# Only once-normalised tokens are transposed and projected; the second normalisation's factor per token is applied as projections leave PSUM

## The chip, the core and the metric
The kernel runs on one core of one Trainium2 chip. The metric is the device time of one execution in microseconds. TensorE (PE) multiplies, VectorE (DVE), ScalarE (ACT) and GpSimd (POOL) compute elementwise, and SyncE (SP) issues all data transfers of this kernel. Each engine works through its own queue in order; semaphores tie the queues together.

## The reference
Tokens X are (2, 2048, 512) in float32. They are normalised once, and the attention layer normalises them again; the feed-forward layer takes the tokens that were normalised once.
```python
xn = _layernorm(x, axis=-1)                    # (x - m) / sqrt(v + 1e-5)
# inside attention, X = xn:
mu = mean(X); var = mean((X - mu) ** 2)
Xn = (X - mu) * rsqrt(var + EPS) * ln_g + ln_b
Q = split_heads(Xn @ Wq + bq)                  # 16 heads of 32
K = split_heads(Xn @ Wk + bk)
V = split_heads(Xn @ Wv + bv)
s = softmax(causal(Q K^T / sqrt(32))) V  @ Wo + bo
g = silu(square(relu(xn @ tern(w_fc)^T)) @ tern(w_proj)^T)
x = x + s * g
```

## The kernel before
There are two blocks, one after the other. The front block (`front_block`) normalises, transposes and projects the tokens and writes queries, keys, values and transposed tokens to DRAM. The second block (`attend_block`) does attention and feed-forward; the diff does not touch it.

The front works through eight groups (`GROUPS`) of 512 tokens. For a group, VectorE takes mean and variance (`statistics`) and writes the once-normalised tokens `xn` (`normalise`); GpSimd computes the two powers (`spread`, `spread_again`) and the twice-normalised tokens `xn2 = xn * r2`, with r2 one factor per token. Mean zero after the first normalisation makes the second one a pure scaling per token. A **unit** is one tile of 128 tokens: TensorE transposes it in four pieces into one of four PSUM banks `tps`, ScalarE copies it out in float16 (`head`), and VectorE subtracts that from the bank to get the float16 remainder (`tail`). There are units of two kinds, "f" from `xn` (`f_head`, `f_tail`, for feed-forward) and "a" from `xn2` (`a_head`, `a_tail`, for the projections).

A group has twelve projection **items** (`PJ_PER`): 0 to 3 queries, 4 to 7 keys, 8 to 11 values. An item is twelve matmuls of 512 columns (head by head, tail by head, head by tail of tokens and weights) into one of four PSUM banks `pjs`. Queries and keys stand with the tokens along the free dimension, values with the tokens on partitions. A q/k item leaves as `qk32` (ScalarE, scale and bias), `qk_head` (GpSimd) and `qk_tail` (VectorE), each in a ring of four, and SyncE stores both halves. A value item leaves by one ScalarE copy `v32`.

The order of everything is written out by hand and is the same list for all engines: `turns_after(g, i)` says which turns on the `tps` banks follow item i of group g: units of the next group, ternary weight tiles ("w"), whole maxima of the weights ("g"), sums, and scores for row maxima ("r"). `AFTER` is the first item after which a unit of the next group stands. A turn waits until the turn four before it has been read out of its bank. VectorE's other work hangs on the same (g, i): the comparisons `above` and `below` over `w_fc` stand in group 1, those over `w_proj` in group 3 at items 4 and 6, and TensorE's ternary transposes of `w_proj` begin after item 8 of group 3. ScalarE takes the absolute sum of each of the two weights, in group 1 after item 4 and in group 2 after item 11. SyncE loads `w_proj` at the start of group 2.

Of the kernel before, what the change touches and what calls it, by code (L numbers as in the profile page):

```python
# [119 lines left out]
AFTER = 2  # L120
# [24 lines left out]
def turns_after(g, i):  # L145
# [3 lines left out]
    if g == 0:  # L149
# [37 lines left out]
def front_block(nc, x, ins, qk_dram, v_dram, xf_dram, kept):  # L187
# [5 lines left out]
    with ExitStack() as ctx:  # L193
# [29 lines left out]
        xn2 = sb("xn2", [P, JT, D], F32)  # L223
        st6, mv = sb("st6", [P, JT, 6], F32), sb("mv", [P, JT, 2], F32)
        var1, r1, var1_r, var2, var2_eps, r2 = (sb(n, [P, JT], F32) for n in ("var1", "r1", "var1_r", "var2", "var2_eps", "r2"))
        f_head, f_tail = sb("f_head", [P, 2, KT, G], F16), sb("f_tail", [P, 2, KT, G], F16)
        a_head, a_tail = sb("a_head", [P, 2, KT, G], F16), sb("a_tail", [P, 2, KT, G], F16)
        qk32 = sb("qk32", [P, RING, G], F32)
# [20 lines left out]
        s_xn, s_xn2 = sem("s_xn"), sem("s_xn2")  # L249
# [3 lines left out]
        s_pj, s_pa, s_ph, s_pt = sem("s_pj"), sem("s_pa"), sem("s_ph"), sem("s_pt")  # L253

        with nc.Block() as block:  # L255
            @block.sync
            def _(sp):
# [21 lines left out]
                load_w(V, wv)  # L279
                load_x(1)  # L280
                load_w(O, wo)
                sp.dma_start(bo_row[:], bo.rearrange("(a n) -> a n", a=1).to_broadcast([P, D])).then_inc(ld_bo, 16)
                for g in range(GROUPS):
# [6 lines left out]
                    for i in range(QK_PER):  # L290
# [9 lines left out]
                        if (g, i) == (GROUPS - 1, 2):  # L300
# [4 lines left out]
                            load_quad_keys(sp, qk_dram, 0, slice(2 * G, S), kb[:, 0, :, 2 * G:S], ld_rest)  # L305
                        if (g, i) == (0, 6):
# [10 lines left out]
                    for j in range(JT):  # L317
                        sp.wait_ge(s_pa, PJ_PER * g + QK_PER + j + 1)
# [17 lines left out]
            def _(pool):  # L336
# [20 lines left out]
                def spread_again(g):  # L357
                    pool.wait_ge(s_vare, g + 1)
                    nc.gpsimd.tensor_tensor(r2[:], var2_eps[:], kept["half"][:], ALU.pow).then_inc(s_r2, 1)
# [9 lines left out]
                for g in range(GROUPS):  # L369
# [20 lines left out]
                    if g == 0:  # L390
                        spread_again(1)
# [1097 lines left out]
```

## Time and profile before

| | us |
|---|---|
| median of 3 runs | 1676.13 (1676.07 to 1677.85) |
| the profiled execution | 1675.66 |
| its span, first to last instruction | 1673.9 |
| TensorE busy in the span | 1605.2 (96%) |
| GpSimd, VectorE, ScalarE busy | 1082.3, 1106.6, 937.5 |
| mean granted clock of TensorE | 0.983 of full speed |

The profiled execution is one run with the profiler on; its span leaves out what lies before the first and behind the last instruction. Busy times are sums over stages with different limits, so a share of the span says little of one stage: for that the trace is read by stretch, by wait and in order of time.

### The profile page before, as it was taken

To read this page: it belongs to the slowest core of one execution; us is meant where nothing else is said; L and a number is where in the kernel's file an instruction comes from. 1 tells how busy PE (TensorE), PEld (TensorE's weight loads), DVE (VectorE), ACT (ScalarE), POOL (GpSimd) and SP (SyncE) were. 2 spreads that over 40 slices of the span, in tenths; PEclk is the share of its full clock that TensorE was granted. 3 is DMA by queue.
4 is the path that set the end of the run, shared out by engine and by line. 5 is a ranking of instruction groups with operands and counts; after the bars stand their busy time and mean duration, and the time that the engine had idled before them with its cause. 6 is when DMAs were issued, how large, how long until landed. Compare 5 with 4: busy or idle time off the path is not lost.

```text
span 1673.9 us, 29031 instructions
## 1 busy us (share of the span) xinstructions
PE 1605.2 (96%) x10929; PEld 741.9 (44%) x10929; DVE 1106.6 (66%) x2441; ACT 937.5 (56%) x1941; POOL 1082.3 (65%) x587
## 2 busy tenths in 40 slices
PE   6889998989999999999999999999999999998986
PEld 4545554434344444434444444444444434343432
DVE  6565545559777877877787777767776777675112
ACT  4344442326575766667576766656575656574630
POOL 2223335104884889488578948795878587797956
PEclk9999999989999999999999999999999999999998
DMA  5435463351103111211311032123213412202225
GB/s 200 159 106 202 142 188 107 123 165 42 36 14 102 36 30 45 71 42 33 101 36 34 22 93 92 62 67 111 79 42 93 114 52 67 93 22 70 77 85 186
DMA packets 118595, 143.97 MB, mean 86 GB/s; under 512 B 8612, under 2 KB 84408, under 8 KB 118456
## 3 DMA queue, kind: packets, MB, share of 16 engines
q1 hardware_dynamic: 118456, 142.12, 27.3%
q8 instruction: 87, 1.43, 0.4%
q14 instruction: 52, 0.43, 0.1%
HBM read 84.16 MB, written 57.67 MB: 85 GB/s over the span
## 4 chain that ended last, share of the span: by engine, by line
PE 58%; POOL 16%; issue 2%; DVE 2%; DMA 1%; ACT 0%; SPq 0%; POOLq 0%; ACTq 0%
POOL acc L1330 13%; PE o_ps L1136 12%; PE mx_ps L106 11%; PE st_ps L1100 11%; PE ff_ps L1201 7%; PE ff_ps L1185 6%; PE mx_ps L1154 5%; PE mx_ps L1170 3%; PE st_ps L1103 2%; PE mx_ps L1150 1%; DVE mx L116 1%; POOL o L1341 1%; POOL s_tl L1336 1%; DMA gt<-gate 1%; POOL y L1350 1%
## 5 line engine op out<-in xcount | busy, mean ns | idle before, releaser
L1262 ACT ACTIVATE w<-st_ps 128x512 f32<-128x512 f32 (+1 forms) x1152 | 595.9, 572 | 391.9 <-PE st_ps L1100 221.6
L1330 POOL TENSOR_TENSOR acc<-acc,w 128x2048 f32<-128x2048 f32 x136 | 616.1, 4530 | 5.0
L116 DVE TENSOR_REDUCE mx<-mx_ps 128x1 f32<-128x512 f32 x752 | 502.4, 685 | 132.7 <-PE mx_ps L106 124.8
L106 PE MATMUL mx_ps<-kb,qc 96*128 96x512 f16 (+2 forms) x1232 | 422.9, 352 | 6.5 <-PEq L255 5.2
L1100 PE MATMUL st_ps<-qc,kb 98*128 98x512 f16 (+3 forms) x1280 | 354.5, 350 | 11.7 <-ACT w L1262 11.5
L1136 PE MATMUL o_ps<-w,vq 128*32 128x512 f32 (+3 forms) x2560 | 294.9, 542 | 0.0
L114 DVE CUSTOM_DVE_ANT_0 mx_ps<-mx_ps,mask_qk 128x128 f32<-128x128 f32 x480 | 235.5, 494 | 55.1 <-PE mx_ps L106 52.4
L1336 POOL TENSOR_TENSOR s_tl<-q,s_hd 128x256 f16<-128x256 f32 x160 | 107.2, 671 | 229.8 <-ACT s_hd L1291 229.7
L106 PEld LDWEIGHTS mx_ps<-kb,qc 96*128 96x128 f16 x1232 | 117.6, 97 | 217.1 <-DVE mx L116 68.7
L1100 PEld LDWEIGHTS st_ps<-qc,kb 98*128 98x128 f16 x1280 | 118.2, 98 | 165.3 <-ACT w L1262 95.7
L1185 PE MATMUL ff_ps<-xf,fc_T 128*128 128x256 f16 x1280 | 189.9, 273 | 0.0
L1185 PEld LDWEIGHTS ff_ps<-xf,fc_T 128*128 128x128 f16 x1280 | 123.4, 98 | 54.9 <-issue 1.1
L1330 POOL TENSOR_TENSOR acc<-w 128x2048 f32<-128x2048 f32 x24 | 108.8, 4533 | 54.8 <-PE mx_ps L1154 44.2
L389 POOL TENSOR_SCALAR qk_head<-qk 128x512 f16<-128x512 f32 x64 | 45.1, 710 | 140.5 <-ACT qk L452 128.0
L1201 PE MATMUL ff_ps<-proj_T,s_hd 128*128 128x512 f16 x320 | 121.6, 380 | 5.0 <-POOL s_tl L1336 5.0
L1201 PE MATMUL ff_ps<-proj_T,s_tl 128*128 128x512 f16 x320 | 121.2, 379 | 0.0
L452 ACT ACTIVATE qk<-pjs,qk_bias,unscale 128x512 f32<-128x512 f32 x64 | 49.6, 777 | 126.6 <-PE pjs L747 126.6
L1404 DVE RECIPROCAL den<-den 128x128 f32<-128x128 f32 x128 | 118.4, 937 | 0.0
L544 DVE TENSOR_TENSOR qk_tail<-qk,qk_head 128x512 f16<-128x512 f32 x64 | 46.7, 733 | 94.6 <-POOL qk_head L389 94.5
L1136 PEld LDWEIGHTS o_ps<-w,vq 128*32 128x32 f32 x2560 | 53.8, 108 | 102.5 <-issue 84.2
L1103 PE MATMUL st_ps<-mask_kq,identb 128*128 128x128 bf16 x512 | 96.8, 221 | 0.0
L1411 DVE SCALAR_TENSOR_TENSOR y<-mx_ps,out_scale,out_bias 128x512 f32<-128x512 f32 x32 | 23.9, 748 | 109.4 <-PE mx_ps L1170 98.7
(143 smaller groups left out, 1897.0 us busy)
## 6 DMA issues: line engine op xcount, KB each, us to landing
xin<-in_L_attn_X SPq DMA_DIRECT2D x8, 1024.0 KB, 6.6
qk_split<-qk_head SPq DMA_DIRECT2D x64, 128.0 KB
qk_split<-qk_tail SPq DMA_DIRECT2D x64, 128.0 KB
v_split<-v SPq DMA_DIRECT2D x32, 256.0 KB, 3.8
qc<-qk_split SPq DMA_DIRECT2D x32, 256.0 KB, 4.0
vq<-v_split SPq DMA_DIRECT2D x16, 512.0 KB, 6.1
xf<-xf_split SPq DMA_DIRECT2D x16, 512.0 KB, 3.6
gate<-g SPq DMA_DIRECT2D x32, 256.0 KB, 2.1
```

The lines of the kernel that those rows point to most:

```text
L106: return nc.tensor.matmul(bank[:, 0:w], q[0:96, h, i * P:(i + 1) * P], k[0:96, h, 0:w], start=True, stop=True)
L114: return nc.vector.tensor_tensor_reduce(bank[:, 0:w], bank[:, 0:w], kept["mask_qk"][:, G - w:G], 1.0, -BIG, ALU.add, ALU.max, mx[:, k % 2, ...
L116: return nc.vector.tensor_reduce(mx[:, k % 2, c, JT * h + i:JT * h + i + 1], bank[:, 0:w], AX.X, ALU.max)
L1100: last = nc.tensor.matmul(to, kb[0:98, u % 2, h, key * P:(key + 1) * P], qc[0:98, k % Q_RING, h, q0:G], start=True, stop=not diagonal)
L1103: last = nc.tensor.matmul(to[:, 0:P], kept["identb"][:], kept["mask_kq"][:], start=False, stop=True)
L1136: last = nc.tensor.matmul(o_ps[d, q0:G], vq[:, key, d], w32[:, n % W_RING, h, at:at + G - q0], start=(key == 0), stop=(key == JT * g + JT ...
L1185: last = nc.tensor.matmul(ff_ps[:, 0:FT], kept["fc_T"][:, k, m * P:(m + 1) * P], xf[:, t, k], start=(k == 0 and t == 0), stop=(k == KT - 1 ...
L1201: last = nc.tensor.matmul(ff_ps[:], w[:, m, t * P:(t + 1) * P], kept["proj_T"][:, m], start=(m == 0 and w is s_hd), stop=(m == HT - 1 and ...
L1262: nc.scalar.activation(w32[:, n % W_RING, h, 0:cols], st_ps[:, (HQ * n + h) % 3, 0:cols], ACT.Exp, scale=SCALE).then_inc(s_exp, 1)
L1330: nc.gpsimd.tensor_tensor(acc[:], first[:], w32[:, n % W_RING], ALU.add).then_inc(s_add, 1)
L1336: nc.gpsimd.tensor_tensor(s_tl[:, m], q32[:, m % 2], s_hd[:, m], ALU.subtract).then_inc(s_sl, 1)
L1404: nc.vector.reciprocal(den[:, k % 2, c], den[:, k % 2, c]).then_inc(s_rec, 1)
```

## The change
Units of kind "a" and `xn2` go. All projections now take `f_head` and `f_tail`, so what reaches PSUM lacks the factor r2 of its token. It is applied on the way out. For values the token is the partition, and ScalarE scales by `r2_v` (r2 times the constant of before). For queries and keys the token is the column, so the factor is needed as a row over all partitions: SyncE stores r2 (512 numbers of 4 bytes from 128 partitions) to DRAM and loads it back as a row broadcast to 128 partitions (`r2_row`), for each group, at items 4 and 6 of the group before. VectorE then evacuates each q/k item with scale and row (`qk_wide`), ScalarE adds the bias twice (`qk32` and `qk_head`), and GpSimd computes `qk_tail`. ScalarE now waits for the landed store of the slot (`st_qk`), which before only GpSimd did. Units stand after items 4 to 7 (`AFTER = 4`), those of group 1 after items 8 to 11 of group 0, and group 1 is normalised after item 3.

```diff
-AFTER = 2
+AFTER = 4
 def group_units(g):
-    if g == 0:
-        return [("x", 0, "a", j) for j in range(JT)] + [("x", 0, "f", j) for j in range(JT)]
-    return [("x", g, part, j) for j in range(JT) for part in ("f", "a")]
+    return [("x", g, j) for j in range(JT)]
...
-        if 4 <= i < 8:
-            turns.append(group_units(0)[i])
         if i >= 8:
-            turns += group_units(1)[2 * (i - 8):2 * (i - 7)]
-    elif g + 1 < GROUPS and 0 <= i - AFTER < 2 * JT:
+            turns.append(group_units(1)[i - 8])
+    elif g + 1 < GROUPS and 0 <= i - AFTER < JT:
...
+                def store_second_scale(g):
+                    sp.wait_ge(s_r2, g + 1)
+                    sp.dma_start(r2_dram[g].rearrange("(j p) -> p j", p=P), r2[:, g % 2], allow_slow_non_contiguous=True).then_inc(st_r2, 16)
+
+                def load_second_scale(g):
+                    sp.wait_ge(st_r2, 16 * (g + 1))
+                    if g >= 2:
+                        sp.wait_ge(s_pa, QK_PER * (g - 1))
+                    sp.dma_start(r2_row[:, g % 2], r2_dram[g].rearrange("(a n) -> a n", a=1).to_broadcast([P, G])).then_inc(ld_r2, 16)
...
+                        if i == 4 and g + 1 < GROUPS:
+                            store_second_scale(g + 1)
+                        if i == 6 and g + 1 < GROUPS:
+                            load_second_scale(g + 1)
...
 # GpSimd
-                    for j in range(JT):
-                        pool.wait_ge(s_xn, JT * g + j + 1)
-                        if g:
-                            pool.wait_ge(s_tp, AT["x", g - 1, "a", j] + 1)
-                        nc.gpsimd.tensor_scalar(xn2[:, j], xn[:, j], r2[:, j:j + 1], 1.0, ALU.mult, ALU.mult).then_inc(s_xn2, 1)
+                    nc.gpsimd.tensor_scalar(r2_v[:, g % 2], r2[:, g % 2], V_SHIFT, 1.0, ALU.mult, ALU.mult).then_inc(s_r2v, 1)
...
-                        nc.gpsimd.tensor_scalar(qk_head[:, i % RING], qk32[:, i % RING], 1.0, 0.0, ALU.mult, ALU.add).then_inc(s_ph, 1)
+                        nc.gpsimd.tensor_tensor(qk_tail[:, i % RING], qk32[:, i % RING], qk_head[:, i % RING], ALU.subtract).then_inc(s_pt, 1)
...
 # ScalarE
+                            act.wait_ge(s_pa, n + 1)
                             if n >= RING:
                                 act.wait_ge(s_pt, n + 1 - RING)
+                                act.wait_ge(st_qk[i % RING], 32 * (n // RING))
-                            nc.scalar.activation(qk32[:, i % RING], pjs[:, i % RING], ACT.Identity, scale=kept["unscale"][:, m:m + 1],
-                                                 bias=qk_bias[:, m, mt:mt + 1]).then_inc(s_pa, 1)
+                            nc.scalar.activation(qk32[:, i % RING], qk_wide[:, i % RING], ACT.Identity,
+                                                 bias=qk_bias[:, m, mt:mt + 1])
+                            nc.scalar.activation(qk_head[:, i % RING], qk_wide[:, i % RING], ACT.Identity,
+                                                 bias=qk_bias[:, m, mt:mt + 1]).then_inc(s_ph, 1)
...
 # VectorE
+                def evacuate(g, i):
+
+                    n = QK_PER * g + i
+                    dve.wait_ge(s_pj, PJ_PER * g + i + 1)
+                    if i == 0:
+                        dve.wait_ge(ld_r2, 16 * (g + 1))
+                    if n >= RING:
+                        dve.wait_ge(s_ph, n + 1 - RING)
+                    m = i // KT
+                    nc.vector.scalar_tensor_tensor(qk_wide[:, i % RING], pjs[:, i % RING], kept["unscale"][:, m:m + 1], r2_row[:, g % 2],
+                                                   ALU.mult, ALU.mult).then_inc(s_pa, 1)
...
                         if (g, i) == (0, 3):
                             statistics(1)
+                            normalise(1)
...
-                        if (g, i) == (0, 7):
-                            normalise(1)
```

How the order moves, on TensorE at the end of group 0. Before, from item 8 (the matmuls with `s_wh` among their waits) on, two units follow each item:
```order
L747 MATMUL pjs<-w_head,a_head 128x512 [waits s_wh,s_pa]
L747 MATMUL pjs<-w_head,a_head 128x512 [waits s_wh] x3
L747 MATMUL pjs<-w_head,a_tail 128x512 x4
L747 MATMUL pjs<-w_tail,a_head 128x512 [waits s_wt] x4
L685 MATMUL tps<-ident,xn 128x128 [waits s_tr,s_xn]
L685 MATMUL tps<-ident,xn 128x128 x3
L685 MATMUL tps<-ident,xn 128x128 [waits s_tt,s_xn2]
L685 MATMUL tps<-ident,xn 128x128 x3
L747 MATMUL pjs<-w_head,a_head 128x512 [waits s_pa]
L747 MATMUL pjs<-w_head,a_head 128x512 x3
```
Now the item is followed by one unit, which waits for `xn` alone, and the next item:
```order
L769 MATMUL pjs<-w_head,f_head 128x512 [waits s_wh,s_pa]
L769 MATMUL pjs<-w_head,f_head 128x512 [waits s_wh] x3
L769 MATMUL pjs<-w_head,f_tail 128x512 x4
L769 MATMUL pjs<-w_tail,f_head 128x512 [waits s_wt] x4
L703 MATMUL tps<-ident,xn 128x128 [waits s_tr,s_xn]
L703 MATMUL tps<-ident,xn 128x128 x3
L769 MATMUL pjs<-w_head,f_head 128x512 [waits s_pa]
L769 MATMUL pjs<-w_head,f_head 128x512 x3
L769 MATMUL pjs<-w_head,f_tail 128x512 x4
```
On VectorE in group 3, from the threshold of `w_proj` (`thr`) to behind the second comparison. Before:
```order
L559 TENSOR_SCALAR thr<-amean 128x1 [waits s_tr]
L561 TENSOR_SCALAR minus_thr<-thr 128x1 [waits s_small]
L544 TENSOR_TENSOR qk_tail<-qk,qk_head 128x512 [waits s_ph,s_small]
L551 TENSOR_TENSOR f_tail<-tps,f_head 128x4x128 [waits s_th]
L566 TENSOR_SCALAR qc<-kb,thr 128x5120 [waits s_asum]
L544 TENSOR_TENSOR qk_tail<-qk,qk_head 128x512 [waits s_ph]
L551 TENSOR_TENSOR a_tail<-tps,a_head 128x4x128 [waits s_th]
L544 TENSOR_TENSOR qk_tail<-qk,qk_head 128x512 [waits s_ph]
L551 TENSOR_TENSOR f_tail<-tps,f_head 128x4x128 [waits s_th]
L569 TENSOR_SCALAR qc<-kb,minus_thr 128x5120
L544 TENSOR_TENSOR qk_tail<-qk,qk_head 128x512 [waits s_ph]
```
Now:
```order
L579 TENSOR_SCALAR thr<-amean 128x1 [waits s_tr]
L581 TENSOR_SCALAR minus_thr<-thr 128x1 [waits s_small]
L564 SCALAR_TENSOR_TENSOR qk_wide<-pjs,unscale,r_row 128x512 [waits s_ph,s_pj,s_small]
L571 TENSOR_TENSOR f_tail<-tps,f_head 128x4x128 [waits s_th]
L586 TENSOR_SCALAR qc<-kb,thr 128x5120 [waits s_asum]
L564 SCALAR_TENSOR_TENSOR qk_wide<-pjs,unscale,r_row 128x512 [waits s_ph,s_pj]
L571 TENSOR_TENSOR f_tail<-tps,f_head 128x4x128 [waits s_th]
L564 SCALAR_TENSOR_TENSOR qk_wide<-pjs,unscale,r_row 128x512 [waits s_ph,s_pj]
L571 TENSOR_TENSOR f_tail<-tps,f_head 128x4x128 [waits s_th]
L589 TENSOR_SCALAR qc<-kb,minus_thr 128x5120
L564 SCALAR_TENSOR_TENSOR qk_wide<-pjs,unscale,r_row 128x512 [waits s_ph,s_pj]
L571 TENSOR_TENSOR f_tail<-tps,f_head 128x4x128 [waits s_th]
```
Between the two comparisons stood two `qk_tail` and two unit tails; now two evacuations of `pjs`, each followed by a unit's tail, stand there. On ScalarE in group 2, items 4 and 5, with the unit's head and the ternary copy. Before:
```order
L452 ACTIVATE qk<-pjs,qk_bias,unscale 128x512 [waits s_pt,s_pj]
L412 ACTIVATE a_head<-tps 128x4x128 [waits s_tp]
L433 ACTIVATE fc_T<-tps 128x4x128 [waits s_tp]
L452 ACTIVATE qk<-pjs,qk_bias,unscale 128x512 [waits s_pt,s_pj]
L412 ACTIVATE f_head<-tps 128x4x128 [waits st_xf1,s_tp]
L433 ACTIVATE fc_T<-tps 128x4x128 [waits s_tp]
```
Now the unit's head stands behind two instructions that wait for the evacuation (`s_pa`) and for the landed store (`st_qk0`, `st_qk1`):
```order
L461 ACTIVATE qk<-qk_wide,qk_bias 128x512 [waits st_qk0,s_pt,s_pa]
L463 ACTIVATE qk_head<-qk_wide,qk_bias 128x512
L421 ACTIVATE f_head<-tps 128x4x128 [waits st_xf1,s_tp]
L442 ACTIVATE fc_T<-tps 128x4x128 [waits s_tp]
L461 ACTIVATE qk<-qk_wide,qk_bias 128x512 [waits st_qk1,s_pt,s_pa]
L463 ACTIVATE qk_head<-qk_wide,qk_bias 128x512
L421 ACTIVATE f_head<-tps 128x4x128 [waits st_xf1,s_tp]
L442 ACTIVATE fc_T<-tps 128x4x128 [waits s_tp]
```

## Rows read from the trace of the kernel before
**Rows 1.** Busy time by stretch: length, then each engine's busy us (instructions)
```profile
24.20:356.80 332.60, 315.75 (x1682) 165.58 (x1682) 182.68 (x385) 125.81 (x195) 94.69 (x114) 0.97 0.44 141
```
**Rows 2.** TensorE's waits, 0 to 375 us: total, times, longest us
```profile
PE tps L700 <- DVE peak L504: 7.2, 1, 7.2
...
PE tps L106 <- DVE mx L114: 3.6, 1, 3.6
PE tps L685 <- POOL xn L365: 3.2, 2, 2.0
PE tps L685 <- DVE xn L492: 1.5, 1, 1.5
...
PE tps L685 <- DVE f_tail L551: 0.6, 1, 0.6
```
**Rows 3.** Groups of instructions, busy us and mean ns, front and whole kernel
```profile
L685 PE MATMUL tps<-ident,xn 128*128 128x128 f32 x256 | 40.3, 285 | 6.4 <-POOL xn L365 3.2 <-DVE xn L492 1.5 <-DVE a_tail L551 1.2
...
L452 ACT ACTIVATE qk<-pjs,qk_bias,unscale 128x512 f32<-128x512 f32 x64 | 49.6, 777 | 126.6 <-PE pjs L747 126.6
...
L412 ACT ACTIVATE f_head<-tps 128x512 f16<-128x512 f32 x32 | 18.9, 589 | 2.0 <-PE tps L685 2.0
...
L551 DVE TENSOR_TENSOR f_tail<-tps,f_head 128x512 f16<-128x512 f32 x32 | 21.9, 684 | 13.4 <-ACT f_head L412 13.4
...
L404 ACT ACTIVATE w_head<-qc,scale 128x512 f16<-128x512 f32 x12 | 7.7, 710 | 3.5 <-DVE unscale L520 3.5
...
L1411 DVE SCALAR_TENSOR_TENSOR y<-mx_ps,out_scale,out_bias 128x512 f32<-128x512 f32 x32 | 23.9, 748 | 109.4 <-PE mx_ps L1170 98.7
...
L1336 POOL TENSOR_TENSOR s_tl<-q,s_hd 128x256 f16<-128x256 f32 x160 | 107.2, 671 | 229.8 <-ACT s_hd L1291 229.7
```
**Rows 4.** TensorE in order of time, group 0 to 1: start, us
```profile
60.84 1.03 PE L747 MATMUL pjs<-w_tail,a_head 128*128 128x512 f16 x4
...
66.95 1.91 PE L747 MATMUL pjs<-w_head,a_head 128*128 128x512 f16 x4
...
70.53 1.04 PE L685 MATMUL tps<-ident,xn 128*128 128x128 f32 x8
...
79.38 1.02 PE L747 MATMUL pjs<-a_head,w_head 128*128 128x512 f16 x4 [0.88 <-ACT a_head L412]
```
**Rows 5.** VectorE and TensorE in order of time, around the wait for peak
```profile
79.98 2.46 DVE L478 BATCH_NORM_STATS2 st<-xin 128x6 f32<-128x512 f32 x4
...
90.03 1.09 DVE L544 TENSOR_TENSOR qk_tail<-qk,qk_head 128x512 f16<-128x512 f32 x1 [3.45 <-POOL qk_head L389]
...
94.98 0.48 PE L700 MATMUL tps<-ident,peak 128*128 128x128 f32 x1 [7.24 <-DVE peak L504]
```
**Rows 6.** TensorE in order of time, group 6 after its wait
```profile
290.99 1.91 PE L747 MATMUL pjs<-a_head,w_head 128*128 128x512 f16 x4
...
294.32 1.03 PE L747 MATMUL pjs<-a_head,w_tail 128*128 128x512 f16 x4
```
**Rows 7.** VectorE and TensorE in order of time, group 3, items 6 to 8
```profile
186.92 2.88 DVE L569 TENSOR_SCALAR qc<-kb,minus_thr 128x5120 f16<-128x5120 f32 x1
...
187.46 1.03 PE L747 MATMUL pjs<-w_head,a_head 128*128 128x512 f16 x4
...
190.05 0.60 PE L685 MATMUL tps<-ident,xn 128*128 128x128 f32 x4
...
190.49 0.22 PE L717 MATMUL tps<-ident,qc 128*128 128x128 f16 x1
```
**Rows 8.** TensorE and GpSimd in order of time, group 2
```profile
124.18 1.03 PE L747 MATMUL pjs<-a_head,w_head 128*128 128x512 f16 x4
...
144.21 0.62 POOL L389 TENSOR_SCALAR qk_head<-qk 128x512 f16<-128x512 f32 x1 [5.42 <-DMA qk_split<-qk_tail]
```
**Rows 9.** The transfer queue of the page; issues, KB each, us to landing
```profile
q1 hardware_dynamic: 118456, 142.12, 27.3%
...
qc<-m_rows SPq DMA_DIRECT2D x64, 4.0 KB, 1.7
```

More of the change, by code:

```diff
@@ L279, in _ @@
                 load_w(V, wv)
+                store_second_scale(0)
                 load_x(1)
+                load_second_scale(0)
                 load_w(O, wo)
@@ L374, in _ @@
                         n = QK_PER * g + i
-                        if g == 0 and i == 4:
+                        if g == 0 and i == 3:
                             spread(1)
+                            spread_again(1)
                         if g == GROUPS - 3:
@@ L406, in head @@
                 def head(unit):
-                    _, g, part, j = unit
+                    _, g, j = unit
                     act.wait_ge(s_tp, AT[unit] + 1)
-                    if part == "f" and g >= 2:
+                    if g >= 2:
                         act.wait_ge(st_xf[g % 2], 64 * (g // 2))
-                    dst = f_head if part == "f" else a_head
-                    nc.scalar.activation(dst[:, g % 2, :, P * j:P * (j + 1)],
+                    nc.scalar.activation(f_head[:, g % 2, :, P * j:P * (j + 1)],
                                          tps[:, AT[unit] % RING].rearrange("p (k n) -> p k n", k=KT), ACT.Copy).then_inc(s_th, 1)
@@ L540, in split_rows @@
                     nc.vector.scalar_tensor_tensor(m_rows[:, k, 1], rows, -1.0 / 256, m_rows[:, k, 0], ALU.mult, ALU.subtract).then_inc(s_tr, 1)
-                def qk_split(g, i):
-                    dve.wait_ge(s_ph, QK_PER * g + i + 1)
-                    nc.vector.tensor_tensor(qk_tail[:, i % RING], qk32[:, i % RING], qk_head[:, i % RING], ALU.subtract).then_inc(s_pt, 1)
+                def evacuate(g, i):
[8 more added lines that the diff above has]
+                                                   ALU.mult, ALU.mult).then_inc(s_pa, 1)
                 def tail(unit):
-                    _, g, part, j = unit
+                    _, g, j = unit
                     dve.wait_ge(s_th, UNIT[unit] + 1)
-                    hi, lo = (f_head, f_tail) if part == "f" else (a_head, a_tail)
                     c = slice(P * j, P * (j + 1))
-                    nc.vector.tensor_tensor(lo[:, g % 2, :, c], tps[:, AT[unit] % RING].rearrange("p (k n) -> p k n", k=KT),
-                                            hi[:, g % 2, :, c], ALU.subtract).then_inc(s_tt, 1)
+                    nc.vector.tensor_tensor(f_tail[:, g % 2, :, c], tps[:, AT[unit] % RING].rearrange("p (k n) -> p k n", k=KT),
+                                            f_head[:, g % 2, :, c], ALU.subtract).then_inc(s_tt, 1)
                 def threshold(c):
@@ L679, in transpose_unit @@
                 def transpose_unit(unit):
-                    _, g, part, j = unit
-                    pe.wait_ge(s_xn if part == "f" else s_xn2, JT * g + j + 1)
+                    _, g, j = unit
+                    pe.wait_ge(s_xn, JT * g + j + 1)
                     bank = turn(unit)
-                    src = xn if part == "f" else xn2
                     for k in range(KT):
-                        last = nc.tensor.transpose(bank[:, k * P:(k + 1) * P], src[:, j, k * P:(k + 1) * P], kept["ident32"][:])
+                        last = nc.tensor.transpose(bank[:, k * P:(k + 1) * P], xn[:, j, k * P:(k + 1) * P], kept["ident32"][:])
                     last.then_inc(s_tp, 1)
@@ L730, in item @@
                     if I >= RING:
-                        pe.wait_ge(s_pa, I + 1 - RING)
+                        old, oi = divmod(I - RING, PJ_PER)
+                        if oi < QK_PER:
+                            pe.wait_ge(s_pa, QK_PER * old + oi + 1)
+                        else:
+                            pe.wait_ge(s_va, JT * old + oi - QK_PER + 1)
                     m, mt = divmod(i, KT)
-                    a_units = max(UNIT[t] for t in group_units(g) if t[2] == "a") + 1
+                    units = UNIT["x", g, JT - 1] + 1
                     if i == 0:
-                        pe.wait_ge(s_th, a_units)
+                        pe.wait_ge(s_th, units)
                     ws = slice(mt * P, (mt + 1) * P)
@@ L738, in item @@
                         if i == 0 and part == 1:
-                            pe.wait_ge(s_tt, a_units)
+                            pe.wait_ge(s_tt, units)
                         for k in range(KT):
@@ L744, in item @@
                                 pe.wait_ge(s_wt, m * KT + k + 1)
-                            a, w = a_tail if part == 1 else a_head, w_tail if part == 2 else w_head
+                            a, w = f_tail if part == 1 else f_head, w_tail if part == 2 else w_head
                             pair = (w[:, m, k, ws], a[:, u, k]) if m < V else (a[:, u, k, ws], w[:, m, k])
```

46 lines of the change are left out of this document (24 added, 22 removed).

## The prediction
> **What bounds the kernel now.** I read the busy time of each engine by stretch first. The projections of the front block run from 24.2 to 356.8 us, and in that stretch TensorE is busy 315.75 of 332.60 us, VectorE 182.68, ScalarE 125.81, GpSimd 94.69 [rows 1]. So the front goes at TensorE's pace, and the change lies wholly in it. The second block is the same code on the same data, and I carry it over unchanged. The list of what TensorE waited for in the front comes next [rows 2]: 7.2 us once for `peak`, 3.6 us once for a masked maximum, 3.2 and 1.5 us for the two normalised tokens, 0.6 us for an `f_tail`. A few more are each 1.2 us or less. The rest of the front is TensorE's own work, of which the change removes 32 of 64 transposed units (four transposes each; 256 transposes in the row, [rows 3]).
>
> **What is removed.** One unit starts at 190.05 and what follows it at 190.49: 0.44 us [rows 7]. TensorE does nothing else then, so 32 x 0.437 = **14.0 us** gained; what one of them took beyond that after a wait is counted below. The copies that fed them (ScalarE 0.59, VectorE 0.68 us a unit [rows 3], and GpSimd's `xn2`) lay beside TensorE.
>
> **Waits that go, group 0 to 1.** Before, TensorE finished item 8 of group 0 at 60.84 + 0.86 = 61.7 (0.86 is a third of a full-clock item) and began item 9 at 66.95 [rows 4]: 5.25 us for two units (0.87), the waits of 1.5 and 2.0 on `xn` and `xn2`, and 0.9 us of slower transposes and handing over. VectorE normalised group 1 after item 7, GpSimd made `xn2` after item 7 too. Now both stand at item 3, and VectorE is through some 10 us before TensorE asks; there is no `xn2`. Item 9 also ran at the half clock after the waits: 66.95 to 70.53, 3.58 us against 2.59 for the full-clock item 187.46 to 190.05 [rows 7]. Together 3.5 + 0.9 + 1.0 = **5.4 us**. The short wait for the last copy before group 1 stays.
>
> **The `peak` wait.** TensorE meets it after three items of group 1 and a unit, at 79.38 + 7.8 + 0.44, and is released at 94.98 [rows 4, 5]. VectorE began the statistics of group 2 at 79.98, then normalised, then sat 3.45 us behind GpSimd [rows 5], which was making `xn2`; two tails and the whole maximum followed. Now VectorE needs only `pjs` there, long finished: 3.45 us of wait and about 0.3 us of a slowed pair of tails go. 15.0 - 3.75 + 0.5 = 11.8 us after the start of group 1, against 7.8 us of TensorE: a wait of 4.0 us stays of 7.2, **3.3 us** gained with the rounding of the handoffs.
>
> **Group 6.** The 3.6 us wait on a maximum [rows 2] comes from VectorE standing behind GpSimd's `xn2` and `qk_head` while the ring of four `tps` banks fills with units placed at items 2 and 3. Both causes go (units begin at item 4, and VectorE evacuates without GpSimd). After the wait eight matmuls took 290.99 to 294.32, 3.33 us, against 1.73 at full clock [rows 6]: 1.6 us more. Against this VectorE now has 0.75 (evacuation) + 0.68 (tail) + 0.5 to 1.3 us (one or two maxima) an item, with ScalarE's turn in its middle, and I find one wait of 0.7 us for a bank at items 5 to 6. 3.6 + 1.6 - 0.7 = **4.5 us**.
>
> **What is added, and the new chain.** Each q/k item was: ScalarE from PSUM 0.78 us [rows 3], then GpSimd, then VectorE, whose part delayed nobody upstream. Now it is VectorE from PSUM with a row operand (no such row in the front; the second block's same form, `y<-mx_ps`, 0.75 us), ScalarE twice from SBUF (nearest the `w_head` row, 0.71 us; I bound it by the two PSUM forms, 0.59 and 0.78), GpSimd a subtraction (`s_tl` has 0.67 us for 256 columns, so at most 1.34 for 512; I take 1.2) [rows 3]. For items 4 to 7, VectorE's evacuation releases ScalarE's two, ScalarE then copies the unit's head, VectorE subtracts its tail, and only then, because its queue is in order, evacuates the next item. That cycle is 0.78 + 1.28 + 0.60 + 0.64 = 3.3 us; TensorE asks for one each 2.59 + 0.44 = 3.03. The lag of 0.3 us an item lasts four items, and TensorE wants an evacuation only four items later (10 us), a bank two units later. So it is hidden, unless a long operation falls into it. I find two places.
>
> Group 3: VectorE's two comparisons over `w_proj` (2.88 us each) stand at items 4 and 6, and TensorE's ternary transposes begin after item 8. Before, the second comparison began at 186.92, ended at 189.80, and TensorE used it at 190.49 [rows 7]: 0.7 us to spare. Now from the end of item 4: first cycle 3.5, comparison 2.8, two cycles 6.6, comparison 2.9, together 15.8 us; TensorE arrives after four items and four units, 12.1 us. A new wait of 3.6 us, and by group 6's row a half clock behind it, 1.6 us: **5.1 us lost**.
>
> Group 2: GpSimd stood 5.42 us for the store of item 0, queued behind the `w_proj` load, until 144.21, 20.0 us after the group's first projection at 124.18 [rows 8]. TensorE did not care. Now ScalarE itself waits for that store at item 4, with the unit's head and a ternary copy behind it. Tail of the unit at 20.0 + 1.3 + 0.6 + 0.8 = 22.7; TensorE wants that bank after 7 items and 7 units, 21.2. 1.4 us, where 0.6 stood [rows 2]: **0.8 us lost**. In the other groups the stores have about 3 us to spare: from the end of an item 0.8 + 1.3 + 1.2 us of work, 1.1 of issue and some 4 of landing, against the 11.3 us (four items and an evacuation) until ScalarE asks for the same slot.
>
> **The scale's way through DRAM.** Eight stores of 512 single numbers and eight loads of 128 rows. Queue 1 moved 118456 packets in 27.3% of 16 engines' 1673.9 us: 62 ns a packet [rows 9]. 32 packets an engine are 2.0 us, with `m_rows`' landing of 1.7 us [rows 9] 3.7 us. SyncE reaches the load two items (5.2 us or more) after the store: hidden; were it not, four value items still lie between SyncE's next stores and the ScalarE instructions that wait for them. Before the first evacuation TensorE has four banks in hand too. Cost 0; bounds 0 and, on one engine, the slow rival below.
> The Trainium skill speaks against this transfer: "DMA: Bandwidth & Descriptors", Specifications, says that below 512 bytes the engines read, modify and write. Were a packet twice 62 ns for it, the landing would be 5.7 us, at the edge of the two items, and the sum would stay the same. No row here shows a 4-byte store.
>
> **Sum.** 14.0 + 5.4 + 3.3 + 4.5 - 5.1 - 0.8 = 21.3 us. The profiled execution took 1675.66 (span 1673.9 and 1.8 around it): 1654.4. The median of the runs is 0.5 above it, so **1655 us**.
>
> **Rivals.**
> The VectorE-ScalarE cycle sets the pace (0.18). For it: the ScalarE instructions could cost the 0.78 of the PSUM form, making 3.4 us, and the maxima of groups 5 and 6 make cycles of over 4. Against it: four items of PSUM in hand. If in five groups three items each waited 0.3 to 1.0 us, 4.5 to 15 us come back: 1659 to 1669.
> The new wait in group 3 does not arise or is short (0.10): the cycle would have to be a third shorter. 1654.8 - 5.1 = 1650.
> Waiting for landed stores moves from GpSimd to ScalarE in more groups than one (0.05): each group with it as in group 2, with a clock loss, 2 to 3 us over six groups: 1667 to 1672.
> Slower (0.03): the 4-byte store goes out on one engine. 512 x 62 ns = 32 us of landing; SyncE stands at item 6 for 27 us, the stores of items 6 and 7 come that much later, and ScalarE misses them at item 2 of the next group by some 8 us: over seven groups 56 us less 21, 1710. It decides from a landing of about 27 us (3 us a group).
> The Trainium skill, same page, "Why a DMA increments its semaphore by 16 and not by 1", has the number of engines follow from the slowest dimension of both sides, 128 here, which gives 16; that is this rival's opposite, and leaves the sum as it is.
> No change (0.02): the waits above together at 18 to 24 us, by no single mechanism.
>
> **The numbers.** The forecast has 0.62 and alone spans 1651 to 1659 (ScalarE 0.59 or 0.78 moves it by 1 to 3 us, the clock after either large wait by 1.6). The range takes in the case of 1650 and most of the first rival: 1649 to 1664. A run of this kernel tells 0.2% (3.4 us) from no change. Faster 0.95, same 0.02, slower 0.03.
>
> **What would show it.** Right: 32 units of transposes; no wait between items 8 and 9 of group 0; about 4 us at `peak`; no wait over 1 us in group 6; a wait of 3 to 4 us before the first `proj` ternary transposes, with the half clock after it; `qk_wide` at 0.75 us; a landing of the scale store below 6 us; the second block as long as now. Wrong: several waits of TensorE on `f_tail` or `qk_wide` in every group, ScalarE idle on stores in groups 3 to 7, or a second block that is longer.

## The result, and the profile after

The changed kernel took 1683.97 us (median of 6 runs, 1682.42 to 1687.18), the kernel before 1677.57 (6 runs, 1676.07 to 1678.72). The ratio is 1.004 with a 95% interval of 1.0027 to 1.0053: the change costs 6.4 us, where 21 us of gain were forecast. The profiled execution took 1682.42 us with a span of 1680.6.

The stretches first, in the columns of [rows 1]. The front is taken from 24.20 to its end; the second row begins 1.0 us ahead of the second block's first matmul.

```profile
24.20:364.20 340.00, 308.40 (x1553) 152.70 (x1550) 163.00 (x352) 146.09 (x227) 105.52 (x93) 0.94 0.51 153
368.60:1680.60 1312.00, 1277.34 (x9198) 565.90 (x9198) 912.07 (x2026) 799.80 (x1728) 979.57 (x449) 0.99 0.23 68
```

The front is 7.4 us longer than in [rows 1], although TensorE is busy 7.35 us less in it and has 129 instruction records fewer (32 units of four transposes are 128); the engine stands for 31.6 us where it stood for 16.85, and the granted clock fell from 0.97 to 0.94. The second block's first matmul, before and now:

```profile
361.99 1.12 PE L106 MATMUL mx_ps<-kb,qc 96*128 96x512 f16 x3 [5.18 <-PEq L255]
```

```profile
369.61 1.12 PE L106 MATMUL mx_ps<-kb,qc 96*128 96x512 f16 x3 [5.28 <-PEq L251]
```

It starts 7.6 us later, and from there to the end the block takes 1311.0 us where it took 1311.9. So the whole loss lies where the change is. The 32 units are gone, but TensorE's busy time falls by less than the 14.0 us forecast for them: the projections' own matmuls are busy 312.4 us where it was 306.1, at the lower clock.

What TensorE waited for from 0 to 375 us answers to [rows 2]:

```profile
PE tps L703 <- DVE f_tail L571: 10.5, 3, 4.7
...
PE tps L106 <- DVE f_tail L571: 8.4, 4, 5.6
...
PE tps L718 <- DVE peak L517: 4.8, 2, 3.8
...
PE pjs L769 <- DVE qk_wide L564: 3.4, 1, 3.4
PE tps L735 <- DVE qc L589: 3.4, 1, 3.4
```

`f_tail` is 18.9 us in seven waits, and 1.2 us more ahead of a ternary transpose. Before it was 0.6 us [rows 2] and one wait of 1.0 that those rows leave out, with 1.2 us for an `a_tail`. It is not VectorE's load: its groups of instructions, and those of ScalarE and GpSimd, come out as forecast (mean ns behind the busy us, then what the engine waited for ahead of them).

```profile
L401 POOL TENSOR_TENSOR qk_tail<-qk,qk_head 128x512 f16<-128x512 f32 x64 | 74.0, 1156 | 171.5 <-ACT qk_head L463 170.5 <-POOL kb L396 0.4
L564 DVE SCALAR_TENSOR_TENSOR qk_wide<-pjs,unscale,r_row 128x512 f32<-128x512 f32 x64 | 47.5, 746 | 46.1 <-PE pjs L769 44.2 <-DMA r_row<-second_scale 1.8
L461 ACT ACTIVATE qk<-qk_wide,qk_bias 128x512 f32<-128x512 f32 x64 | 46.0, 719 | 153.5 <-DVE qk_wide L564 101.2 <-DMA qk_split<-qk_tail 52.2
```

The number to see is the last one of the third row: ScalarE stood 52.2 us for `qk_split<-qk_tail`, the landed store of a slot that it wants to write again (10 waits, the longest 8.6 us). The evacuation waited 1.8 us once for the landed row of scales.

How such a wait comes about can be followed in groups 4 and 5. SyncE's queue in order of time: start, how long the issue took, what was issued.

```profile
222.33 0.50 SPq L265 DMA_DIRECT2D second_scale<-r  x1
...
227.72 2.01 SPq L325 DMA_DIRECT2D qk_split<-qk_head  x1
229.77 3.31 SPq L325 DMA_DIRECT2D qk_split<-qk_tail  x1
233.80 0.34 SPq L271 DMA_DIRECT2D r_row<-second_scale  x1
...
241.94 5.54 SPq L331 DMA_DIRECT2D v_split<-v  x4
...
254.03 0.72 SPq L325 DMA_DIRECT2D qk_split<-qk_head  x1
...
264.19 1.24 SPq L265 DMA_DIRECT2D second_scale<-r  x1
...
266.74 6.92 SPq L325 DMA_DIRECT2D qk_split<-qk_tail  x1
```

An unhindered issue of a store takes 0.50 to 0.54 us, as the first two behind the scale store of 222.33 still do. The next two take 2.01 and 3.31, and behind the one of 264.19 one takes 6.92. From 90 us on, 12 issues of these stores take over 2 us; in the kernel before none does. SyncE is late from there on. ScalarE, in the same columns (in brackets its idle time before, and the releaser):

```profile
245.01 0.72 ACT L461 ACTIVATE qk<-qk_wide,qk_bias 128x512 f32<-128x512 f32 x1 [2.69 <-DVE qk_wide L564]
...
262.71 0.72 ACT L461 ACTIVATE qk<-qk_wide,qk_bias 128x512 f32<-128x512 f32 x1 [8.60 <-DMA qk_split<-qk_tail]
...
274.89 0.72 ACT L461 ACTIVATE qk<-qk_wide,qk_bias 128x512 f32<-128x512 f32 x1 [6.92 <-DMA qk_split<-qk_tail]
```

Item 0 of group 5 is ready for its store at 245.01 + 0.7 + 0.7 and GpSimd's 1.16, about 247.6; SyncE reaches it at 254.03. ScalarE then stands at item 4 until 262.71 for that store, with the unit's head behind it in its queue, VectorE's tail behind the head, and TensorE's bank behind the tail. TensorE waited 4.62 us at 265.40 and 5.59 us at 277.48, both on `f_tail`.

The list of issues (KB each, median us to landing) has the stores of the scale:

```profile
second_scale<-r SPq DMA_DIRECT2D x8, 2.0 KB, 12.7
```

For the landing of the 2 KB 3.7 us were forecast; it took 12.7.

### The profile page after: what moved, and what is told of

Read it like the earlier page. It is cut to its first block, busy times and chain, and to the rows that moved or that the text cites. A ratio compares the mean times of both kernels' runs of the same rounds, so it can differ in the third digit from the quotient of the medians.

```text
span 1680.6 us, 28762 instructions
## 1 busy us (share of the span) xinstructions
PE 1597.6 (95%) x10801; PEld 729.1 (43%) x10801; DVE 1087.0 (65%) x2409; ACT 957.6 (57%) x1973; POOL 1090.8 (65%) x563
## 2 busy tenths in 40 slices
DMA packets 123971, 146.08 MB, mean 87 GB/s; under 512 B 12964, under 2 KB 88760, under 8 KB 123832
## 3 DMA queue, kind: packets, MB, share of 16 engines
q1 hardware_dynamic: 123832, 144.24, 28.4%
## 4 chain that ended last, share of the span: by engine, by line
PE 58%; POOL 16%; issue 2%; DVE 2%; DMA 1%; ACT 0%; SPq 0%; POOLq 0%; ACTq 0%
POOL acc L1352 13%; PE o_ps L1158 12%; PE mx_ps L106 11%; PE st_ps L1122 11%; PE ff_ps L1223 7%; PE ff_ps L1207 6%; PE mx_ps L1176 5%; PE mx_ps L1192 3%; PE st_ps L1125 2%; PE mx_ps L1172 1%; DVE mx L116 1%; POOL o L1363 1%; POOL s_tl L1358 1%; DMA gt<-gate 1%; POOL y L1372 1%
## 5 line engine op out<-in xcount | busy, mean ns | idle before, releaser
L1122 PE MATMUL st_ps<-qc,kb 98*128 98x512 f16 (+3 forms) x1280 | 354.8, 351 | 11.9 <-ACT w L1284 11.7
L401 POOL TENSOR_TENSOR qk_tail<-qk,qk_head 128x512 f16<-128x512 f32 x64 | 74.0, 1156 | 171.5 <-ACT qk_head L463 170.5
L461 ACT ACTIVATE qk<-qk_wide,qk_bias 128x512 f32<-128x512 f32 x64 | 46.0, 719 | 153.5 <-DVE qk_wide L564 101.2
L1304 ACT ACTIVATE r<-ff_ps 128x256 f32<-128x256 f32 x160 | 61.4, 384 | 55.8 <-PE ff_ps L1207 55.6
```

Source lines behind the costliest of these rows:

```text
L1122: last = nc.tensor.matmul(to, kb[0:98, u % 2, h, key * P:(key + 1) * P], qc[0:98, k % Q_RING, h, q0:G], start=True, stop=not diagonal)
```

## The experiments

Three mechanisms stood against each other. S: the scatter of 512 elements of 4 bytes holds up what is issued behind it. W: ScalarE's wait for the landed store is the loss by itself, with four slots and the large transfers at a group's start. C: the cycle of VectorE and ScalarE, the forecast's own first rival. And, for S, whether it is the store, the load back, the number of elements or the order in one queue. Each was timed beside the kernel before (1677.57 us beside the change, 1677.99 beside e1 to e4, 1676.11 beside e5 to e8). A ratio is known to 0.12 to 0.16%, 2 to 2.7 us.

| kernel | median us | ratio to before, 95% |
|---|---|---|
| the change | 1683.97 | 1.0040 (1.0027 to 1.0053) |
| e1_no_scale | 1659.4 | 0.9891 (0.9875 to 0.9907) |
| e2_slots8 | 1666.64 | 0.9932 (0.9920 to 0.9944) |
| e3_both | 1650.99 | 0.9843 (0.9830 to 0.9856) |
| e4_before_scatter | 1695.82 | 1.0108 (1.0093 to 1.0123) |
| e5_store_only | 1682.19 | 1.0031 (1.0020 to 1.0043) |
| e6_rows16 | 1668.09 | 0.9939 (0.9925 to 0.9952) |
| e7_slots8_rows16 | 1655.84 | 0.9871 (0.9856 to 0.9886) |
| e8_act_queue | 1696.9 | 1.0114 (1.0098 to 1.0129) |

**Without the scale's way, e1_no_scale.** Stores and loads of the scale go for groups 1 to 7, seven of eight, and with them GpSimd's wait for a landed scale. Every group is scaled with group 0's row, so the kernel leaves out that part of the computation.

```
-                        if i == 4 and g + 1 < GROUPS:
-                            store_second_scale(g + 1)
-                        if i == 6 and g + 1 < GROUPS:
-                            load_second_scale(g + 1)
...
-                        dve.wait_ge(ld_r2, 16 * (g + 1))
+                        dve.wait_ge(ld_r2, 16)
...
-    ... kept["unscale"][:, m:m + 1], r2_row[:, g % 2],
+    ... kept["unscale"][:, m:m + 1], r2_row[:, 0],
```

> The changed kernel without the way of the second scale through DRAM for groups 1 to 7 (no store of 4-byte elements, no load back; every group's projections are scaled with the row of group 0, so this part of the result is wrong). Theory S (the scatter of 512 elements of 4 bytes holds up the stores of heads and tails behind it, ScalarE waits for them): ScalarE's waits for landed stores fall from 52 us to the few that stand at the start of a group (5 us of (1,4) and the like), PE's waits for f_tail go from 18.9 us to some 5, and the time is about 1660 us. Theory W (the landed-store wait itself is the loss: four slots, and at each group's start the stores of v, xf and the load of x, 3 MB, stand ahead in the queue, as the 8.6 us wait of item (5,4) began before the scatter was issued): the waits at items (g,4) stay, those at (g,6) shorten, and the time is 1672 to 1680 us. Theory C (the cycle DVE, ScalarE, DVE alone costs it): no change, 1680 or more.

Measured 1659.4 us: 24.6 us less than the change by the medians, 0.0149 of before by the ratios. S's number, nearly, though the four runs lie between 1655.5 and 1662.6. The waits, of TensorE and of ScalarE (us in total, times, longest):

```profile
PE tps L713 <- DVE peak L512: 4.8, 2, 3.8
...
PE tps L106 <- DVE f_tail L566: 3.7, 3, 2.5
PE tps L730 <- DVE qc L584: 3.4, 1, 3.4
PE tps L698 <- DVE f_tail L566: 3.4, 2, 2.2
```

```profile
ACT qk L456 <- DMA qk_split<-qk_tail: 9.6, 3, 3.7
```

ScalarE's waits for landed stores fall from 52.2 to 9.6 us, TensorE's on `f_tail` from 18.9 to 7.1. From 90 us on, no issue of a store takes over 2 us. The two waits that the forecast had placed, for `peak` and for `qc`, are the same as in the change. The same place in group 5 shows the lateness handed on: first SyncE, then ScalarE at items 0 and 4.

```profile
222.31 5.39 SPq L327 DMA_DIRECT2D v_split<-v  x4
...
233.88 0.71 SPq L321 DMA_DIRECT2D qk_split<-qk_head  x1
```

```profile
229.90 0.72 ACT L456 ACTIVATE qk<-qk_wide,qk_bias 128x512 f32<-128x512 f32 x1 [2.69 <-DVE qk_wide L559]
...
242.36 0.72 ACT L456 ACTIVATE qk<-qk_wide,qk_bias 128x512 f32<-128x512 f32 x1 [3.36 <-DMA qk_split<-qk_tail]
```

Here SyncE begins the stores of `v` 7.6 us ahead of ScalarE's item 0 (222.31 and 229.90); in the change it was 3.1 us (241.94 and 245.01). The two hindered issues behind group 4's scatter took 5.3 - 1.0 = 4.3 us more than usual, nearly the whole difference of 4.5. Other issues behind it were a little longer too, so this is a match of sizes and no proof. It suggests that item (5,4)'s wait, which begins before group 5's own scatter, comes in good part from group 4's: 8.60 us there, 3.36 here. What remains here is as theory W has it: the stores of `v` and `xf` and the load of `x` stand ahead at each group's start.

**Eight slots, e2_slots8.** `qk_head` and `qk_tail` get eight buffers and eight semaphores.

```
-    qk_head, qk_tail = sb("qk_head", [P, RING, G], F16), sb("qk_tail", [P, RING, G], F16)
+    qk_head, qk_tail = sb("qk_head", [P, SLOTS, G], F16), sb("qk_tail", [P, SLOTS, G], F16)
...
-                                act.wait_ge(st_qk[i % RING], 32 * (n // RING))
+                            if n >= SLOTS:
+                                act.wait_ge(st_qk[i % SLOTS], 32 * (n // SLOTS))
```

> The changed kernel with eight slots instead of four for qk_head and qk_tail (eight semaphores for their stores), the scatter kept. ScalarE then waits for a store issued eight items earlier. Theories S and W both say that the waits for landed stores go and that the time is 1657 to 1664 us; S says that a wait of SP for the landed scatter stays, without cost. Theory C: 1680 or more, with PE's waits for f_tail still there.

Measured 1666.64 us, 17.3 us less than the change, but 2.6 us over what S and W allowed. ScalarE has no wait for a landed store any more, and TensorE's on `f_tail` are 1.8 us. A part of the scatter's price is left all the same. Two waits show where most of it went. The first is for the scale itself: VectorE's evacuations of group 3 begin late.

```profile
154.75 0.34 SPq L272 DMA_DIRECT2D r_row<-second_scale  x1
```

```profile
160.01 2.73 DVE L566 SCALAR_TENSOR_TENSOR qk_wide<-pjs,unscale,r_row 128x512 f32<-128x512 f32 x4 [16.07 <-issue]
```

```profile
PE pjs L771 <- DVE qk_wide L566: 4.5, 1, 4.5
```

The profile names no releaser for the 16.07 us. The row's load was issued 5.3 us ahead of their end, and such loads land in 5.2 to 7.0 us here, so it is very likely what VectorE waited for. SyncE was late with it because it stood for the landed scatter and its issues were hindered; the banks in hand did not cover that, and TensorE waited 4.5 us. The expectation had this wait of SyncE without cost. The second is at the end of the front:

```profile
PE mx_ps L106 <- PEq L252: 10.3, 1, 10.3
```

```profile
338.86 2.84 SPq L332 DMA_DIRECT2D v_split<-v  x4
341.75 2.66 SPq L338 DMA_DIRECT2D qc<-m_rows  x4
```

The first `mx_ps` of the second block comes at 349.25 after an idle stretch of 10.28 us, where it was 5.2 us in the other kernels: SyncE is so late that it issues the last stores at 338.86 and the rows of maxima at 341.75, and the second block begins behind them.

**Both, e3_both.** The two edits above together.

> Both edits at once: eight slots, and no second scale through DRAM for groups 1 to 7 (their projections get the scale of group 0, so this part of the result is wrong). S and W: about 1656 us, the forecast of 1655 plus what was not foreseen; within 3 us of eight slots alone. If the scatter cost something that more slots don't hide (PE or DVE slowed, SP late with x), eight slots alone is slower than this by more than 3 us. Theory C: 1680 or more.

Measured 1650.99 us, the fastest of all. Eight slots alone are 15.6 us slower than this, far more than 3: the scatter costs 15.6 us that more slots do not hide, and the two waits above make 4.5 + 5.1 = 9.6 of them. And C falls: with the cycle of VectorE and ScalarE as it was, TensorE waits 1.8 us for `f_tail`.

```profile
PE tps L732 <- DVE qc L586: 3.4, 1, 3.4
...
PE tps L700 <- DVE f_tail L568: 1.2, 1, 1.2
...
PE tps L106 <- DVE f_tail L568: 0.6, 2, 0.4
```

More slots are worth 17.3 us with the scatter and 8.4 us without.

**The scatter in the kernel before, e4_before_scatter.**

```
+                def store_second_scale(g):
...
+                    sp.dma_start(r2_dram[g].rearrange("(j p) -> p j", p=P), kept["half"][:], allow_slow_non_contiguous=True).then_inc(st_r2, 16)
...
+                        if i == 4 and g + 1 < GROUPS:
+                            store_second_scale(g + 1)
+                        if i == 6 and g + 1 < GROUPS:
+                            load_second_scale(g + 1)
```

Group 0's store and load are added at the start.

> The kernel before the change with the same 8 scatters (512 elements of 4 bytes) and 8 broadcast loads added at the same places of SP's queue; what they move is a constant and is not used. In it GpSimd waits for the landed stores, with no unit's head behind it, and PE waits only for ScalarE's evacuation. Theory S with the slots as the link: within 0.2% of before, 1676 to 1679 us, since nothing that PE waits for stands behind the store wait. If the scatter slows the kernel whatever waits for it (DMA engines, SP late with x or the weights): 1684 or more. Theory W: no change, 1676 to 1679 us.

Measured 1695.82 us, 17.8 us above before. The theory that the link is ScalarE's new wait alone falls with this: nothing of the change is in this kernel but the transfers, which here are all eight. GpSimd waits for landed stores 43.7 us in 13 waits, where it was 11.7 in 4, and that reaches TensorE through VectorE, whose `qk_tail` stands in front of the unit's tail:

```profile
272.63 0.62 POOL L409 TENSOR_SCALAR qk_head<-qk 128x512 f16<-128x512 f32 x1 [3.51 <-DMA qk_split<-qk_tail]
```

```profile
273.28 0.69 DVE L564 TENSOR_TENSOR qk_tail<-qk,qk_head 128x512 f16<-128x512 f32 x1 [4.69 <-POOL qk_head L409]
273.89 0.68 DVE L571 TENSOR_TENSOR f_tail<-tps,f_head 128x512 f16<-128x512 f32 x1
```

```profile
284.07 0.29 PE L106 MATMUL tps<-kb,qc 96*128 96x128 f16 x1 [5.31 <-DVE f_tail L571]
284.15 1.91 PE L767 MATMUL pjs<-w_head,a_head 128*128 128x512 f16 x4
```

The last row is the half clock behind a wait, 1.91 us for four matmuls that take 1.03.

**The store without the load, e5_store_only.** Only the loads for groups 1 to 7 go, as in e1_no_scale; every group is again scaled with group 0's row.

> The changed kernel with all 8 scatters, but the row of the scales loaded back for group 0 alone (the other groups' projections get group 0's scales: this part of the computation is changed). The second scale's way as a whole, store and load, was worth 24.5 us (1684.0 with it, 1659.4 without). If it is the store of 512 elements: 1679 to 1684 us. If it is the broadcast load of 256 KB, or SP standing until the scatter has landed (19.1 us in 8 waits) with all later stores behind it: 1660 to 1666 us.

Measured 1682.19 us. The load back of 256 KB and SyncE's standing for the landing (18.2 to 21.2 us in eight waits in the kernels that have it) are worth 1.8 us, which is within the uncertainty of the two ratios; the store of 2 KB is the price. ScalarE waits 51.8 us for landed stores, as in the change.

**Elements of 16 bytes, e6_rows16.** The scale is stored in the order of the partitions, and the evacuation reads the row with a stride.

```
-    sp.dma_start(r2_dram[g].rearrange("(j p) -> p j", p=P), r2[:, g % 2], allow_slow_non_contiguous=True)
+    sp.dma_start(r2_dram[g].rearrange("(p j) -> p j", p=P), r2[:, g % 2])
...
-    nc.vector.scalar_tensor_tensor(qk_wide[:, i % RING], pjs[:, i % RING], ..., r2_row[:, g % 2],
+    nc.vector.scalar_tensor_tensor(qk_wide[:, i % RING].rearrange("q (j p) -> q j p", j=JT), ...,
+                                   r2_row[:, g % 2].rearrange("q (p j) -> q j p", j=JT),
```

> The changed kernel, computing the same, with the scale stored in the order of the partitions: 128 elements of 16 bytes instead of 512 of 4 bytes, and VectorE's evacuation reads the row with a stride of 16 bytes. If the store's price goes by the number of elements, a quarter of 24.5 us stays: 1659.4 + 6.1 = 1665 to 1666 us, with the store landed some 2 to 4 us after its issue. If it goes by being a store of few bytes at all, no change: 1680 or more. If VectorE pays for the stride (746 ns per evacuation now), its row shows it, and 64 evacuations lie mostly behind PE.

Measured 1668.09 us (1664.2 to 1669.4): 15.9 us less than the change for two lines. The expected quarter would have been 1665 to 1666. The landing is halved, not 2 to 4 us, and VectorE does pay for the stride:

```profile
second_scale<-r SPq DMA_DIRECT2D x8, 2.0 KB, 6.7
```

```profile
L564 DVE SCALAR_TENSOR_TENSOR qk_wide<-pjs,unscale,r_row 128x512 f32<-128x512 f32 x64 | 72.1, 1132 | 32.7 <-PE pjs L771 32.7
```

ScalarE's waits for landed stores are 11.3 us in 4, and from 90 us on one issue of a store takes over 2 us, by 0.1. The page's count of packets on SyncE's queue falls from 123832 to 120760, by 384 for each of eight stores: 512 elements less 128.

An evacuation takes 1132 ns instead of 746. The Trainium skill, "SBUF — State Buffer", in its section on the DMA port swizzle (Door 1), has SBUF read in lines of 16 bytes, with a penalty for each access that goes to a new line; 16 bytes is the stride here, and the row agrees; no run tries another stride. The 2 us above the expectation may be that stride or the spread of the runs; they were not told apart.

**Eight slots and 16 bytes, e7_slots8_rows16.** The two edits together.

> The same with eight slots for heads and tails, computing the same as the changed kernel. By the number of elements: 1651.0 without the scale's way, 1666.6 with it, so 1651.0 + 15.6 / 4 = 1655 us. If the price does not go by elements: 1666.

Measured 1655.84 us against 1655 expected by a quarter of 15.6 us. This is the fastest kernel that computes all of it: 0.9871 (0.9856 to 0.9886) of before, 28.1 us below the change. 4.9 us are left above e3_both, for the 128 elements, the loads and the stride together. The wait before the ternary transposes is 4.6 us here, with the longer evacuations in front of it, where it is 3.4 with the short ones. Elements became fewer and longer in one edit, so the two are not separated.

**Another queue, e8_act_queue.** ScalarE issues the scatters, group 0's ahead of its first heads.

```
+                        if i == 4 and g + 1 < GROUPS:
+                            act.wait_ge(s_r2, g + 2)
+                            nc.scalar.dma_start(r2_dram[g + 1].rearrange("(j p) -> p j", p=P), r2[:, (g + 1) % 2], allow_slow_non_contiguous=True).then_inc(st_r2, 16)
```

> The changed kernel, computing the same, with the scatters of 4-byte elements issued by ScalarE on its own queue (group 0 behind the second weight's gain, the others ahead of item 4 of each group) instead of SP's; all other transfers stay on SP's. If the price is the order in SP's queue (the heads and tails stand behind the scatter's elements in one row): 1660 to 1668 us. If it is the time that the DMA engines spend on 512 elements, whichever queue they come from: within 4 us of 1684, and ScalarE's waits for landed stores stay at some 50 us.

Measured 1696.9 us, 12.9 us slower than the change: neither expectation. The price is not the order in SyncE's queue, since it is higher without it. SyncE's own issues are hindered as before, though the scatter is not among them: from 90 us on, 10 issues of a store take over 2 us, the longest 7.38. ScalarE waits for landed stores 61.5 us; the longest one follows the scatter of group 6:

```profile
258.87 0.37 ACTq L450 DMA_DIRECT2D second_scale<-r  x1
277.15 0.72 ACT L459 ACTIVATE qk<-qk_wide,qk_bias 128x512 f32<-128x512 f32 x1 [16.96 <-DMA qk_split<-qk_tail]
```

The stretches of 4 us around it, the last three columns being clock, busy share of the DMA engines and GB/s:

```profile
254.00:258.00 4.00, 4.00 (x20) 1.85 (x19) 0.75 (x1) 2.35 (x4) 3.80 (x4) 1.00 1.02 330
...
262.00:266.00 4.00, 4.00 (x22) 2.12 (x21) 0.00 (x0) 0.00 (x0) 3.63 (x3) 1.00 1.05 83
266.00:270.00 4.00, 0.85 (x4) 0.20 (x2) 0.00 (x0) 0.00 (x0) 0.00 (x0) 0.97 0.55 36
```

With engines shown as full in both, 330 GB/s are moved ahead of the scatter and 83 behind it. So a scatter slows the transfers around it, whichever queue it comes from. The Trainium skill's page "DMA: Bandwidth & Descriptors" has in "Issuing engines are not separate DMA queues" that transfers of all issuing engines run on the same 16 DMA engines and interleave; the run agrees.

Full engines are not the rule, though. In the change itself, while SyncE's issue of 6.92 us (266.74 to 273.66) lasts, the records show the engines mostly idle:

```profile
272.00:274.00 2.00, 0.00 (x0) 0.00 (x0) 0.00 (x0) 0.00 (x0) 0.00 (x0) 1.00 0.13 13
```

What the stores stand for there, the records do not show. It stays open which part of a transfer's way the scatter blocks. Why its own queue is worse than SyncE's stays open too: a scatter issued by ScalarE does not wait for the transfers that stand ahead in SyncE's queue, and may meet the stores and the load of `x` at a group's start. That is argued from the times of issue and was not tried.

## Why the prediction was wrong

**Right.** The second block is not longer (1311.0 us from its first matmul, 1311.9 before). 32 units of transposes are gone. There is no wait between items 8 and 9 of group 0, and group 1 begins at 68.58 where it began at 79.38:

```profile
68.58 1.02 PE L769 MATMUL pjs<-f_head,w_head 128*128 128x512 f16 x4 [0.92 <-ACT f_head L421]
...
80.29 0.47 PE L718 MATMUL tps<-ident,peak 128*128 128x128 f32 x1 [3.78 <-DVE peak L517]
...
191.19 0.23 PE L735 MATMUL tps<-ident,qc 128*128 128x128 f16 x1 [3.42 <-DVE qc L589]
```

The forecast had 4.0 us for the wait at `peak` (3.78) and 3.6 us for the new wait of group 3 (3.42); `qk_wide` at 0.75 us (0.746), ScalarE's two between 0.59 and 0.78 (0.719, 0.706), GpSimd's at 1.2 (1.156). In group 6 a wait of 0.7 us was forecast; there are three, of 0.65, 0.58 and 1.55 us. With the scale's way taken out for seven groups and nothing else, the kernel stands 18.6 us below before (1677.99 - 1659.4), and the sum said 21.3: within the uncertainty of that run.

**Wrong: the scale's way through DRAM, "Cost 0".** It costs 24.6 us, and that alone turns the forecast's sign: 21.3 - 24.6 is 3.3 us slower; 6.4 were measured. Two things failed in it. The landing, in which the scatter's own time was a term of 2.0 us, was worked out as 3.7 us from the mean time of a packet, 62 ns [rows 9], a mean over packets of some 1.2 KB; it was 12.7. The Trainium skill's page "DMA: Bandwidth & Descriptors", Specifications, says that below 512 bytes the engines read, modify and write; the prediction worked out 5.7 us from it, which is nearer, and still less than half. The Trainium skill, same page, in "Rules for kernel authors", says that a last dimension that is not contiguous becomes a descriptor per element; the packet counts agree: 4224 on ScalarE's queue in e8_act_queue are 528 for each of eight stores, 512 and 16 more. And the cost was looked for in the wrong place: it was asked whether anyone waits for the scale. With four slots hardly anyone does: leaving out the load and SyncE's wait gives 1.8 us. (With eight slots that answer fails as well, by the 4.5 us of e2_slots8.) What the store does to the transfers around it was put at nothing without being asked. Those are the 128 KB stores that ScalarE waits for, and they were late.

**Wrong: "In the other groups the stores have about 3 us to spare".** That was worked out with some 4 us of landing and a SyncE that stands ready. With the scatter ScalarE waited 52.2 us in ten places. The term for group 2, a wait of 1.4 us, was 4.73, and 2.19 without the scale's way (142.63 and 131.23). Even without the scatter ScalarE waits 9.6 us in three places, with 3 MB of `v`, `xf` and `x` at a group's start in SyncE's queue ahead of the first stores: 3.36 us at item (5,4). This is the third rival of the forecast, given 0.05 and 1667 to 1672 us. With the scatter it carries most of the loss, as eight slots give back 17.3 us; without it they give 8.4, and e3_both stands 4 us below the forecast. Of these the sum had charged 0.8 for group 2; what else the slots save was not worked out, and how much they would have given the kernel before was not tried.

**The rival on the other side** had the mechanism nearly right and the size wrong. It said: a slow store, SyncE standing at item 6, ScalarE missing its slots, decided from a landing of about 27 us. 12.7 us were enough, since with four slots it is not SyncE's own wait that does the harm (e5_store_only: 1.8 us for it and the load), but what the scatter does to the stores issued around it.

**The first rival, the cycle of VectorE and ScalarE,** was given 0.18. With both causes of late stores gone (e3_both) TensorE waits 1.8 us for tails, 1.2 of it ahead of the front: the cycle costs nothing that can be told, except in group 3, where the forecast had it. Moving the tails one item later, which would break that cycle, was not tried.

## What to carry to other kernels

Price a small transfer by its elements and by who shares the DMA engines with it, not by its bytes or by who reads it: 512 elements of 4 bytes, stored seven times and loaded back as rows, cost 15.6 to 24.6 us here, with 14 KB stored in all. The stores were nearly all of it. When a transposed vector has to go through DRAM, write the side with whole rows for each partition and pay the stride once, on chip. And before moving a wait for a landed store to another engine, list what stands behind it in that engine's queue, and take the landing from the fullest stretch of the queue, not from its median; a deeper ring was worth 8.4 us where the store was not even slowed.

## What the runs showed that was not expected

- The packet records do not show what a scatter costs. On its own queue (e8_act_queue) it stands with 0.2% of 16 engines' 1697 us, 3.4 us of all engines for the eight together, while one of them took 11.6 us to land. Part of the time shows in the other queue's packets, in the stretch of 83 GB/s at full engines above; in the change the engines look idle while stores wait, 13 GB/s at a share of 0.13. The length of SyncE's issues shows it best: over 2 us in 12 of the change's stores and 9 of e5_store_only's, in none of e1_no_scale's and one of e6_rows16's.

```profile
q10 hardware_dynamic: 4224, 0.02, 0.2%
```

- A row operand read with a stride of 16 bytes makes VectorE's operation on 128 x 512 values 1132 ns instead of 746, with PSUM as the other operand.
- SyncE's lateness does not seem to be made up at a group's end: after 4.3 us of hindered issues in group 4 it is 4.5 us later at the start of group 5.
- A scatter on a second queue hurt more than on the first one: 12.9 us.
